# A hidden layer kept multiplied by its weights' power of two

### What does this kernel compute?

```python
        scores = jnp.einsum('bnhd,bmhd->bhnm', q, k) * scale
        attn = jax.nn.softmax(scores, axis=-1)
        out = jnp.einsum('bnhm,bmhd->bnhd', attn, v).reshape(B, N, IMAGE_DIM)
        h = jax.nn.relu(out @ W1 + b1)
        return h @ W2 + b2
...
    x = x + jnp.tanh(g_xattn[0]) * _L0_xattn_ref(_layernorm(x, axis=-1), ctx_768, ...)
    x = x + jnp.tanh(g_ffn[0]) * _L0_ffn_ref(_layernorm(x, axis=-1), ...)
```

### What does the change do?

The relu no longer multiplies by `w_unscale`. Since the factor is a positive power of two, relu(s z + s b1) = s relu(z + b1): the bias is multiplied once by `w_scale`, h stays multiplied by it, and the scalar of the last multiply-add is the tanh times `w_unscale`. The immediate scale 1.0 takes the place of the column in the relu.

```diff
@@ scalar engine, relus(b, c)
                 act.wait_ge(h_in_psum, 2 * b + c + 1)
+                if b == 0 and c == 0:
+                    act.wait_ge(b1_scaled_ready, 1)
...
                         act.activation(to[:, 2 * c + j, :], (G_UP_A, G_UP_B)[c][:, j * N:(j + 1) * N], ACT.Relu,
-                                       scale=w_unscale[:, 2:3], bias=b1_cols[:, 2 * c + j:2 * c + j + 1]).then_inc(relu_done, 1)
+                                       bias=b1_scaled[:, 2 * c + j:2 * c + j + 1]).then_inc(relu_done, 1)
@@ vector engine, weights_low()
                 dve.tensor_scalar(b2g_rows[:], b2_rows[:], tanh_g[:, 0:1], None, ALU.mult).then_inc(b2g_ready, 1)
+                dve.wait_ge(w_scale_done, 1)
+                dve.tensor_scalar(b1_scaled[:], b1_cols[:], w_scale[:, 2:3], None, ALU.mult).then_inc(b1_scaled_ready, 1)
@@ vector engine, weight_scales()
                 dve.tensor_tensor(ffn_scale[:], ffn_scale[:], w_unscale[:, 0:1], ALU.mult).then_inc(w_top_done, 1)
+                dve.wait_ge(tanh_ready, 1)
+                dve.tensor_tensor(mlp_scale[:], tanh_g[:, 0:1], w_unscale[:, 2:3], ALU.mult).then_inc(mlp_scale_ready, 1)
@@ vector engine, add_mlp(b, u, t)
                 if t == 0:
                     dve.wait_ge(xb_done, b + 1)
-                dve.scalar_tensor_tensor(out=x1[:, u, t, :], in0=T_DOWN[t][:, 0:D], scalar=tanh_g[:, 0:1],
+                    if b == 0:
+                        dve.wait_ge(mlp_scale_ready, 1)
+                dve.scalar_tensor_tensor(out=x1[:, u, t, :], in0=T_DOWN[t][:, 0:D], scalar=mlp_scale[:, 0:1],
                                          in1=xb[:, b % 3, t, :], op0=ALU.mult, op1=ALU.add).then_inc(x1_done, 1)
```

More of the change, by code:

```diff
@@ L103, in gated_block @@
         tanh_g = sb("tanh_g", [P, 2])
+        b1_scaled, mlp_scale = sb("b1_scaled", [P, HC]), sb("mlp_scale", [P, 1])
         ffn_scale = sb("ffn_scale", [P, 1])
@@ L217, in gated_block @@
         comb_rounded = sem("comb_rounded")
+        b1_scaled_ready, mlp_scale_ready = sem("b1_scaled_ready"), sem("mlp_scale_ready")
         gate_in_psum, gate_op, gate_exp = sem("gate_in_psum"), sem("gate_op"), sem("gate_exp")
```

### What did one profiled run look like?

The page is one execution under the profiler, slowest core; times in us unless marked ns, Lnnn a source line. Parts: engine busy times, 40 slices in busy tenths (PEclk is TensorE's granted clock), DMA queues, the critical chain, the costliest instruction groups (busy, mean ns, idle before and its releaser), DMA issues.

```text
span 995.5 us, 26221 instructions
## 1 busy us (share of the span) xinstructions
PE 940.3 (94%) x9410; PEld 672.8 (68%) x9410; DVE 851.1 (85%) x2137; ACT 738.0 (74%) x1517; POOL 652.1 (66%) x856
## 2 busy tenths in 40 slices
PE   3669999999999999999999999999999999999997
PEld 2446767767777776776777677667767776776753
DVE  5787888888988888898888889888888988888875
ACT  4856878777787877777787777778777877877661
POOL 5435666667766667776666777666677766667643
PEclk9988999999999999999999999999999999999999
DMA  6000000000000000000000000000000000000000
GB/s 197 27 15 11 15 15 26 25 25 22 17 24 15 25 26 25 23 15 25 15 25 25 25 23 15 24 16 26 25 25 22 16 15 25 25 12 12 12 13 22
DMA packets 17472, 24.62 MB, mean 25 GB/s; under 512 B 2798, under 2 KB 8896, under 8 KB 17344
## 3 DMA queue, kind: packets, MB, share of 16 engines
q1 hardware_dynamic: 17344, 22.94, 7.1%
HBM read 14.54 MB, written 8.39 MB: 23 GB/s over the span
## 4 chain that ended last, share of the span: by engine, by line
PE 59%; POOL 16%; DVE 13%; issue 6%; ACT 5%; DMA 0%; POOLq 0%; DVEq 0%; ACTq 0%
PE e L737 17%; PE g L737 16%; POOL k_block L427 9%; PE t L920 6%; DVE h_lo L1279 6%; POOL p_lo L373 6%; PE t L786 5%; DVE acc L1201 3%; PE g L937 3%; PE s L871 2%; ACT p_hi L558 2%; PE g L746 2%; PE s L806 1%; PE g L947 1%; PE s L807 1%
## 5 line engine op out<-in xcount | busy, mean ns | idle before, releaser
L373 POOL TENSOR_TENSOR p_lo<-p_f,p_hi 77x512 f16<-77x512 f32 x160 | 183.6, 1163 | 220.0 <-ACT p_hi L558 220.0
L737 PE MATMUL e<-we_hi,x2T_lo 128*128 128x512 f16 x496 | 189.1, 381 | 0.0
L737 PE MATMUL e<-we_lo,x2T_hi 128*128 128x512 f16 x496 | 188.6, 380 | 0.0
L737 PE MATMUL e<-we_hi,x2T_hi 128*128 128x512 f16 x496 | 188.5, 380 | 0.0
L557 ACT ACTIVATE p_f<-t 77x512 f32<-77x512 f32 x256 | 151.9, 593 | 24.7 <-PE t L786 24.3
L1201 DVE SCALAR_TENSOR_TENSOR acc<-e,comb,acc 128x256 f32<-128x256 f32 x307 | 145.8, 475 | 13.1 <-PE e L737 10.7
L558 ACT ACTIVATE p_hi<-t 77x512 f16<-77x512 f32 x256 | 152.0, 594 | 0.0
L1246 DVE TENSOR_REDUCE row_max<-s 128x6 f32<-128x462 f32 (+1 forms) x192 | 108.5, 579 | 20.8 <-PE s L871 20.2
L806 PEld LDWEIGHTS s<-v_hi,p_lo 77*128 77x128 f16 x1024 | 83.3, 96 | 36.5 <-issue 20.2
L806 PE MATMUL s<-v_hi,p_lo 77*128 77x17 f16 x1024 | 97.8, 172 | 9.0 <-DVE p_lo L1184 4.1
L634 ACT ACTIVATE scaled<-e,comb 128x256 f32<-128x256 f32 x126 | 57.5, 496 | 53.9 <-PE e L737 53.9
(11 more groups left out here) (193 smaller groups left out, 2878.3 us busy)
## 6 DMA issues: line engine op xcount, KB each, us to landing
x_sb<-in_x SPq DMA_DIRECT2D x32, 256.0 KB, 2.6
out<-acc SPq DMA_DIRECT2D x32, 256.0 KB, 2.0
we_f<-in_L_ffn_expert_W SPq DMA_DIRECT2D x2, 1024.0 KB, 10.0
y_sb<-in_ctx SPq DMA_DIRECT2D x32, 57.8 KB
w_f<-in_L_xattn_W SPq DMA_DIRECT2D x2, 512.0 KB, 7.3
wq_f<-in_L_xattn_Wq SPq DMA_DIRECT2D x1, 256.0 KB, 4.4
wkv_f<-in_L_xattn_Wk SPq DMA_DIRECT2D x1, 192.0 KB, 2.8
wkv_f<-in_L_xattn_Wv SPq DMA_DIRECT2D x1, 192.0 KB, 4.0
```

Of the source, the lines that this page charges most:

```text
L373: pool.tensor_tensor(p_lo[:, r].rearrange("m h n -> m (h n)"), p_f[:, r, :], p_hi[:, r].rearrange("m h n -> m (h n)"), ALU.subtract).then_ ...
L737: mm = pe.matmul(out_ap, a, c, start=(i == 0), stop=(i == n - 1))
```

### How fast was the old version?

| what | before |
|---|---|
| median of 3 runs | 998.3 us (995.79 to 999.69) |
| the profiled execution, its own time | 997.24 us |
| its span in the trace | 995.5 us |
| TensorE matmuls busy | 940.3 us (94%) |
| VectorE busy | 851.1 us (85%) |
| ScalarE busy | 738.0 us (74%) |
| GpSimd busy | 652.1 us (66%) |
| granted TensorE clock, mean | 0.988 of full |

### What happened to the run time?

About level: a run takes 0.33% less time than it did.

The changed kernel took 995.01 us (median of 10 runs, 991.61 to 996.38), the kernel before 997.97 us (10 runs, 995.58 to 999.69). The ratio is 0.9967, with a 95% interval of 0.9955 to 0.998: 3.3 us less, a third of a per cent. In the profiled execution, 995.26 us by its own time, the span was 993.5 us.

The account below looks back on a forecast made before the run. The prediction took TensorE to bound the kernel, busy 940.3 of 995.5 us. At most 0.9 us from h_lo, minus a few tenths in the first step, left about nothing on 998.3 us: 997.8 us, between 993.5 and 1001.5.

Parts of the forecast that it names:

- A relu without its scale column takes about 500 ns: ScalarE's eight relu passes per batch element: a relu with bias alone takes about 500 ns, against 576 with both columns.
- ScalarE is relieved of 19 us: ScalarE, 256 relu passes in all: some 0.075 us less in each, 19 us of its 738.
- VectorE comes late to h_lo because of its own queue: VectorE, behind the relus: h_lo waits only 0.9 us for them, while TensorE's weight loads wait 11.5 us for h_lo.
- little of the 19 us reaches the end: ScalarE behind the relus: the time won goes into its wait for an expert's product, 50.7 us in all.
- The two added VectorE operations cost well under 1 us: VectorE in the first step: two tiny added operations, well under 1 us together.
- at most 0.9 us from h_lo, minus a few tenths: Whole kernel: 0.9 us at most gained at h_lo, a few tenths lost in the first step, about nothing on 998.3 us.
- It would end slower, at about 1004 us: Earlier ScalarE passes beside VectorE's work lengthen it 0.2 us in each of 32 steps, 6 us; slower by over 0.5%: 0.09.

Follow-up runs that it names:

- the gap alone: The kernel before with the change's two new tiles declared at the same place but unused, moving later tiles by 64 bytes: 994.57 us, ratio 0.9974.
- the first three experiments: Against the kernel before: its two tiles added unused, 994.57 us; the whole change with its tiles declared last, 997.01 us; the changed kernel unedited again, 994.32 us.

### Why was the prediction right about the change and missed the gain?

The main cause of the measured 3.3 us is a side effect of the two new tiles: they move every tile declared behind them by 64 bytes in each partition. The kernel before with two such unused tiles, and nothing else of the change, took 994.57 us against 997.36 us (ratio 0.9974, 0.9962 to 0.9985), the same ratio as the changed kernel run beside it. The whole change with its tiles declared last, so that nothing moved, took 997.01 us (0.9993, 0.9976 to 1.0011). The granted clock of TensorE does not account for it: at a mean clock of 0.975 or less the medians were 997.6 us before (16 executions), 998.1 us for the change with nothing moved (8), 994.7 us for the two unused tiles alone (8) and 995.2 us for the changed kernel (8).

Below, a step is the time in which the kernel repeats itself in the middle of the run, once for each batch element; the query product multiplies `wq` by the normalised input xnT, and the down product multiplies `w2` by h. Point by point:

- *A relu without its scale column takes about 500 ns, and ScalarE is relieved of 19 us.* Right, and a little too low. The recorded mean went from 575 to 475 ns, but the recorded lengths of back-to-back passes overlap; from start to start they went from 0.45 to 0.36 us, 0.09 us in each of 256 passes, or 23 us, less where a relu now waits for the product. ScalarE's busy time fell by 21.1 us. The Trainium skill, in "ScalarE: Activation LUTs", section "What ACT_TABLE_LOAD costs", puts each per-partition pointer operand at about 93 ns; the 0.09 us from start to start agrees.
- *VectorE comes late to h_lo because of its own queue, so little of the 19 us reaches the end.* Right. TensorE's weight loads waited 11.5 us for h_lo before and after (10.6 and 10.2 us in a second trace of either kernel), while ScalarE's wait for an expert's product grew from 50.7 to 68.6 us. In the middle of the run the last relu of a step now ends 0.7 us ahead of the h_lo that reads it. The shorter relus are worth about 0.02 us a step, some 0.5 us in 28 steps: 29.067 to 29.052 and 29.043 us with the tiles moved, 29.107 and 29.129 to 29.101 us with the tiles in place. These differences are about as large as that between two traces of one program (0.022 us), so the gain from the relus is small and not shown to be other than nought. In whole time, the change with nothing moved was 0.35 us faster than the kernel before, well within its interval.
- *The two added VectorE operations cost well under 1 us.* Right. In the trace of the changed kernel they took 0.15 and 0.23 us, and with no tile moved the changed kernel was not slower than the one before.
- *The sum: at most 0.9 us from h_lo, minus a few tenths, about nothing on 998.3 us.* This step failed. What it says of the change's own work holds, but it has no term for instructions that the change leaves alone, as if each would last as long as before. The query product, which the change doesn't touch, went from a median of 286 ns a matmul to 280, and a run of 15 matmuls of the down product from 2.06 to 2.03 us. With only h_f, h_hi, h_lo and the tiles behind them moved, the down product's run fell to 2.02 us and the query product stayed at 286 ns, which fits that each product follows the place of its own tiles. With the two unused tiles alone the steady step is shorter by 0.05 us (29.067 against 29.118, the mean of two traces); in some 28 steady steps that is 1.4 us of the 2.8 us by which that kernel was faster.
- *It would end slower, at about 1004 us, if the earlier relus made VectorE's work longer.* This did not happen: VectorE was busy for 849.4 us, 851.1 before. The 1004 us lay outside the range of 993.5 to 1001.5 us that was given, so that range did not cover this rival.

The range held the measured time, and the reasoning on the relus held too. The gain that there was came by a way that the prediction didn't name; that the time stayed within the range owes nothing to a term of the sum.

What stays open is the other half of the 2.8 us, and why the place of a tile matters at all. Two traces with nearly the same granted clock (0.79, 0.58 and 0.77 in the first three stretches of 30 us with the kernel before, 0.78, 0.59 and 0.77 with the two unused tiles) have spans of 996.0 and 994.4 us. Of these 1.6 us, 23 steady steps give 0.9, the time ahead of them 0.6, and the time behind them 0.1; the rest of the 2.8 us is in no trace, as the traced execution with the unused tiles took 996.16 us, more than the 994.57 us of the median.

The steady step alone does not order the kernels either. Moved by 128 bytes instead of 64, the tiles gave a query matmul of 284 ns, between the two, a step of 29.069 us and a time of 0.9996 of before (0.9981 to 1.0011); with an unused tile of 64 bytes right ahead of h_f the step was 29.073 us and the time 1.0 of before (0.9986 to 1.0014). Both steps are as short as with the two unused tiles (29.067 us), whose time was 0.9974 of before, and the interval of this ratio, 0.9962 to 0.9985, does not meet the 0.9986 to 1.0014 of that kernel. At a mean clock of 0.975 or less these two kernels took medians of 997.6 and 997.7 us (7 executions each) and the kernel before, run beside them, 998.6 us (13), so the gain of about 1 us that their steps promise may be there; but that median of the kernel before was 997.6 us in the earlier set, and so this isn't firm. So the runs show that the moved tiles make the kernel faster, and that two products of float32r tiles become shorter with them, but not that these two products are all of it, nor why they do.

### What carries over to other kernels?

Taking work off an engine pays only where that engine ends a wait; here, of 21 us taken off ScalarE, 18 went into one wait for an expert's product, as the waits and the order of time in one step had told. A change that declares a new tile also moves all tiles behind it, and here that alone was worth 0.26%: when a small difference is to be put down to an idea, run the tile declaration alone and the idea with its tiles declared last. For differences of this size compare many executions at about the same granted clock, the length of steady steps and the duration of untouched instructions, and not one execution's span; none of these alone was enough here.

### What did the runs show of the hardware that was not expected?

- A float32r matmul of 128x256 took a median of 286 ns or 280 to 281 ns in the recorded times, depending on whether its tile xnT and the tiles around it lay 64 bytes further on (284 ns at 128 bytes); the values repeated in two traces of either kernel.
- The recorded length of a ScalarE pass depends on what runs ahead of it: passes that the change doesn't touch, the scaled expert products, went from a mean of 496 to 474 ns with shorter passes ahead of them, while in the kernel with the gap alone they stayed at 496.
- One program's span went from 993.5 to 991.3 us between two executions, with a mean granted clock of 0.973 and 0.987. The 29 runs of the kernel before beside the first three experiments lay between 993.94 and 999.8 us. One kernel thus scatters by more than the 3.3 us of the change, and a single execution of each says nothing.
